# Attention values of a row tile: high-half matmuls in one run, low-half matmuls in another, with separate signals

## The diff under test

`weigh` is cut into two loops over the four chunks: first all sixteen matmuls of high halves, then all sixteen of low halves. The one count `probsT_used` becomes two, `highs_used` and `lows_used`, each raised once per chunk. ScalarE's rounding waits for `highs_used`, GpSimd's and VectorE's subtractions wait for `lows_used` besides what they waited for, and what follows the whole tile waits for `lows_used`.

```diff
--- before.py
+++ after.py
@@ -130,7 +130,8 @@
         last_transposed = sem("last_transposed")
         last_hi_ready = sem("last_hi_ready")
         last_split = sem("last_split")
-        probsT_used = sem("probsT_used")
+        highs_used = sem("highs_used")
+        lows_used = sem("lows_used")
         pv_lo_ready = sem("pv_lo_ready")
         pv_rest_ready = sem("pv_rest_ready")
         pv_sum_ready = sem("pv_sum_ready")
@@ -272,7 +273,10 @@
                                         ALU.subtract).then_inc(yT_split, 1)
 
             def split_probsT(l, t, j):
-                pool.wait_ge(probsT_hi_ready, C * (l * T + t) + j + 1)
+                g = l * T + t
+                pool.wait_ge(probsT_hi_ready, C * g + j + 1)
+                if not (isinstance(t, int) and g == 0):
+                    pool.wait_ge(lows_used, C * (g - 1) + j + 1)
                 nc.gpsimd.tensor_tensor(probsT_lo[:, j, :], probsT[:, j, :], probsT_hi[:, j, :].bitcast(F32),
                                         ALU.subtract).then_inc(probsT_split, 1)
 
@@ -396,7 +400,7 @@
 
             def scale_pv_lo(l, t, b):
                 g = l * T + t
-                act.wait_ge(probsT_used, C * (g + 1))
+                act.wait_ge(lows_used, C * (g + 1))
                 act.wait_ge(inv_sum_ready, g + 1)
                 if not (isinstance(t, int) and g < 2):
                     act.wait_ge(pv_sum_ready, g - 1)
@@ -409,7 +413,7 @@
                 if isinstance(t, int) and g == 0:
                     act.wait_ge(m_ready, L)
                 else:
-                    act.wait_ge(probsT_used, C * (g - 1) + j + 1)
+                    act.wait_ge(highs_used, C * (g - 1) + j + 1)
                     act.wait_ge(probsT_split, C * (g - 1) + j + 1)
                 nc.scalar.copy(probsT_hi[:, j, :], probsT[:, j, :]).then_inc(probsT_hi_ready, 1)
 
@@ -422,7 +426,8 @@
 
             def round_last(j):
                 act.wait_ge(last_transposed, j + 1)
-                act.wait_ge(probsT_used, C * (LAST - 1) + j + 1)
+                act.wait_ge(highs_used, C * (LAST - 1) + j + 1)
+                act.wait_ge(probsT_split, C * (LAST - 1) + j + 1)
                 nc.scalar.copy(probsT_hi[:, j, :], scores[:, j, :]).then_inc(last_hi_ready, 1)
 
             def exponentials(l, s, b):
@@ -611,6 +616,7 @@
 
             def rest_of_last(j):
                 dve.wait_ge(last_hi_ready, j + 1)
+                dve.wait_ge(lows_used, C * (LAST - 1) + j + 1)
                 nc.vector.tensor_tensor(probsT_lo[:, j, :], scores[:, j, :], probsT_hi[:, j, :].bitcast(F32),
                                         ALU.subtract).then_inc(last_split, 1)
 
@@ -655,7 +661,7 @@
             def last_tile():
                 t, b = T - 1, 1
                 g = (L - 1) * T + t
-                dve.wait_ge(probsT_used, C * (g + 1))
+                dve.wait_ge(lows_used, C * (g + 1))
                 nc.vector.scalar_tensor_tensor(out=pv_sum[:, b, :], in0=pv[:, b, 0:D],
                                                scalar=inv_sum[:, b:b + 1], in1=x_all[:, L - 1, t, :],
                                                op0=ALU.mult, op1=ALU.add).then_inc(pv_sum_ready, 1)
@@ -905,14 +911,15 @@
                         pe.wait_ge(last_hi_ready, j + 1)
                     if isinstance(t, int) and t == 0 and j == C - 1:
                         pe.wait_ge(wh_split, (l + 1) * U)
-                    first, final = j == 0, j == C - 1
                     for i in range(JB):
                         m, hi = j * JB + i, probsT_hi[:, j, i * P:(i + 1) * P]
                         if whole:
-                            nc.tensor.matmul(pv[:, b, :], hi, wh[:, m, :], start=first and i == 0, stop=False)
+                            mm = nc.tensor.matmul(pv[:, b, :], hi, wh[:, m, :], start=m == 0, stop=False)
                         else:
-                            nc.tensor.matmul(pv[:, b, 0:D], hi, wh[:, m, 0:D], start=first and i == 0, stop=False)
-                            nc.tensor.matmul(pv[:, b, 0:D], hi, wh[:, m, D:2 * D], start=False, stop=False)
+                            nc.tensor.matmul(pv[:, b, 0:D], hi, wh[:, m, 0:D], start=m == 0, stop=False)
+                            mm = nc.tensor.matmul(pv[:, b, 0:D], hi, wh[:, m, D:2 * D], start=False, stop=False)
+                    mm.then_inc(highs_used, 1)
+                for j in range(C):
                     if whole:
                         pe.wait_ge(probsT_split, C * g + j + 1)
                     else:
@@ -920,8 +927,8 @@
                     for i in range(JB):
                         m, lo = j * JB + i, probsT_lo[:, j, i * P:(i + 1) * P]
                         mm = nc.tensor.matmul(pv[:, b, 0:D], lo, wh[:, m, 0:D], start=False,
-                                              stop=final and i == JB - 1)
-                    mm.then_inc(probsT_used, 1)
+                                              stop=m == T - 1)
+                    mm.then_inc(lows_used, 1)
 
             pe.wait_ge(consts_ready, 2)
             for _ in range(WARM_UP):
```

## The program it belongs to

```python
def _gat_layer(x, W, adj):
    proj = x @ W                              # 2048 x 512
    Wh, Ws = jnp.split(proj, 2, axis=-1)
    scores = Wh @ Ws.T                        # 2048 x 2048
    a = jax.nn.softmax(scores, axis=-1) * adj
    out = a @ Wh                              # the values
    return jax.nn.leaky_relu(out + x, 0.01)

y = x
for l in range(2):
    y = _gat_layer(y, W_stack[l], adj)
return _layernorm(x + y, axis=-1)
```

## Baseline

| what | value |
|---|---|
| device time, median of 3 runs | 438.73 us (438.71 to 438.87) |
| device time of the profiled execution | 437.71 us |
| its span, from the first to the last instruction | 435.8 us |
| busy: PE / PE weight load / VectorE / ScalarE / GpSimd | 97% / 82% / 80% / 49% / 59% |
| 95 to 205 us (row tiles of the first layer): PE busy, waits of the weight loads | 110.00 of 110 us, none |
| 250 to 385 us (row tiles of the second layer): PE busy, waits of the low halves' weight loads for GpSimd | 133.27 of 135 us, 5.7 us in 14 waits |

### One profiled run, no edit

One profiled execution on the slowest core, in us unless ns is written; L12 is line 12 of the kernel. 1 busy time (PEld: TensorE's weight loads), 2 busy tenths in 40 slices (PEclk: granted clock), 3 DMA queues, 4 the chain that ended last, 5 costly groups with the idle time before them and its releaser, 6 DMA issues.

```text
span 435.8 us, 8059 instructions
## 1 busy us (share of the span) xinstructions
PE 423.8 (97%) x2234; PEld 358.7 (82%) x2234; DVE 346.6 (80%) x626; ACT 213.7 (49%) x507; POOL 258.9 (59%) x273
## 2 busy tenths in 40 slices
PE   8999999999999999999999999999999999999994
PEld 7888888888888888888888878787888888888774
DVE  3635799989898888898544678999999999999965
ACT  4523465555454545545423355545555555555550
POOL 2110166656565656664641025888889989888882
PEclk9999999999999999999999999999999999999999
DMA  8402767676666666766400276657666666676401
GB/s 287 195 0 60 208 188 205 182 199 186 199 186 199 184 200 184 202 182 193 134 0 2 66 211 185 196 178 211 198 203 192 203 193 202 194 202 190 121 12 38
DMA packets 33399, 71.62 MB, mean 164 GB/s; under 512 B 8800, under 2 KB 12896, under 8 KB 29280
## 3 DMA queue, kind: packets, MB, share of 16 engines
q1 hardware_dynamic: 27424, 63.20, 48.4%
q10 hardware_dynamic: 5952, 8.13, 7.4%
HBM read 36.70 MB, written 2.10 MB: 89 GB/s over the span
## 4 chain that ended last, share of the span: by engine, by line
PE 52%; DVE 17%; POOL 12%; issue 8%; ACTq 4%; ACT 3%; DMA 1%; DVEq 1%; POOLq 1%; SPq 0%
PE pv L912 13%; DVE probs L589 10%; POOL probsT_lo L276 7%; PE scores L881 7%; PE scores L882 7%; PE scores L880 7%; PE pv L922 7%; ACTq L447 3%; POOL resid L286 2%; PE scores L858 2%; POOL pv_lo L281 2%; DVE bank_max L570 2%; PE scores L860 2%; PE scores L859 2%; DVE probsT L606 1%
## 5 line engine op out<-in xcount | busy, mean ns | idle before, releaser
L276 POOL TENSOR_TENSOR probsT_lo<-probsT,probsT_hi 128x512 fp32r<-128x512 f32 x124 | 168.4, 1385 | 3.9 <-ACT probsT_hi L414 3.9
L912 PE MATMUL pv<-wh,probsT_hi 128*128 128x512 f32 x496 | 135.0, 394 | 0.4 <-ACT probsT_hi L414 0.3
L589 DVE TENSOR_TENSOR probs<-probs,adj_sb 128x512 f32<-128x512 f32 x128 | 109.9, 905 | 19.4 <-ACT probs L434 17.2
L434 ACT ACTIVATE probs<-scores,neg_max 128x512 f32<-128x512 f32 x128 | 86.4, 688 | 75.6 <-DVE neg_max L575 75.2
L271 POOL TENSOR_TENSOR yT_lo<-yT,yT_hi 128x256 fp32r<-128x256 f32 x32 | 23.7, 741 | 131.9 <-ACT yT_hi L395 131.9
L880 PE MATMUL scores<-keys_hi,yT_hi 128*128 128x512 f32 x256 | 100.3, 392 | 1.0 <-ACT probs L434 1.0
L881 PE MATMUL scores<-keys_lo,yT_hi 128*128 128x512 f32 x256 | 100.0, 391 | 0.0
L882 PE MATMUL scores<-keys_hi,yT_lo 128*128 128x512 f32 x256 | 99.9, 390 | 0.0
L912 PEld LDWEIGHTS pv<-wh,probsT_hi 128*128 128x128 f32 x496 | 86.6, 189 | 13.7 <-issue 0.8
L922 PEld LDWEIGHTS pv<-wh,probsT_lo 128*128 128x128 f32 x512 | 76.3, 188 | 18.8 <-POOL probsT_lo L276 9.6
L570 DVE TENSOR_REDUCE bank_max<-scores 128x1 f32<-128x512 f32 x128 | 84.9, 683 | 7.6 <-PE scores L882 7.2
(11 more groups left out here) (85 smaller groups left out, 376.8 us busy)
## 6 DMA issues: line engine op xcount, KB each, us to landing
adj_sb<-in_adj_dram SPq DMA_DIRECT2D x32, 1024.0 KB, 5.2
moved<-probs SPq DMA_DIRECT2D x372, 64.0 KB, 2.0
moved<-probs ACTq DMA_DIRECT2D x124, 64.0 KB, 2.3
out_dram<-normed SPq DMA_DIRECT2D x16, 128.0 KB, 4.9
moved<-in_L_gnn_W_stack_dram SPq DMA_DIRECT2D x2, 512.0 KB, 6.3
x_all<-in_x_dram SPq DMA_DIRECT2D x2, 512.0 KB, 5.9
x_all<-in_x_dram SPq DMA_DIRECT2D x1, 768.0 KB, 8.1
x_all<-in_x_dram SPq DMA_DIRECT2D x1, 256.0 KB, 2.9
```

Of the source, the lines that this page charges most:

```text
L276: nc.gpsimd.tensor_tensor(probsT_lo[:, j, :], probsT[:, j, :], probsT_hi[:, j, :].bitcast(F32), ALU.subtract).then_inc(probsT_split, 1)
L434: nc.scalar.activation(probs[:, c * BANK:(c + 1) * BANK], scores[:, c, :], ACT.Exp, bias=neg_max[:, b:b + 1], accum_out=bank_sum[:, b, c:c ...
L589: nc.vector.tensor_tensor(chunk, chunk, allowed, ALU.mult).then_inc(masked, 1)
L912: nc.tensor.matmul(pv[:, b, :], hi, wh[:, m, :], start=first and i == 0, stop=False)
```

## On the chip

The edit hardly moved the run time (-0.27%).

| | before | after |
|---|---|---|
| device time, median of 12 runs each | 438.80 us | 437.67 us |
| ratio after / before, 95% interval | | 0.9973 (0.9961 to 0.9985) |
| device time of the profiled execution | 437.71 us | 437.05 us |
| its span | 435.8 us | 435.2 us |
| busy: PE / PE weight load | 97% / 82% | 97% / 83% |

The kernel became 0.27% faster, 1.1 to 1.2 us, with an interval of 0.15 to 0.39% (0.7 to 1.7 us). That is about half of the 2.1 us that were forecast.

What follows compares the result with a forecast made beforehand. TensorE was taken to bound the first layer and the stretch between layers, and a loop of masks, ScalarE's queue and GpSimd the second layer's row tiles. 1.0 + 0.5 + 0.6 = 2.1 us off 438.73 gave 436.6 us, range 435.2 to 438.2.

Steps and rivals of the forecast that it cites:

- The switches of width: First layer's tiles: gathering each kind of matmul saves three 0.02 us switches a tile, about 1.0 us over sixteen tiles.
- The change of layer: Between the layers: TensorE's 0.29 us wait for the first low chunk goes, 0.5 us with the switches around it.
- The last tile: Very last tile: TensorE's 0.51 us wait for VectorE's remainder goes, 0.6 us with the switches around it.
- The second layer: Second layer's row tiles: chain bypasses TensorE, 5.7 us of low-half waits only gather before the last chunk; counted as nothing.
- The rival that was named: GpSimd's four subtractions per tile, second layer: added waits at 0.06 us lose 3.4 us, giving 440.0 us; slower by over 0.2%: 0.08.

## Review

### Why the forecast was right in direction and nearly twice too large

**The main cause.** Putting the high halves in one run and the low halves in another makes TensorE's matmul stream shorter and frees it of some waits: 0.80 us in twelve row tiles of the first layer, 0.45 us over the change of layer, 0.78 us in the last tile, by the two traces. Against that, the first row tile of the first layer became 1.44 us longer (5.87 to 7.31 us), because the run of high halves needs the last remainder of `wh` (the values matrix) earlier and TensorE stands 1.50 us for it. The kernel went from 438.80 to 437.67 us, 1.1 to 1.2 us faster where 2.1 us were forecast. With the old order kept in each layer's first tile alone it took 436.50 us beside 438.60 us, 2.2 us faster (1.6 to 2.9): the stall is the main part of what was missing.

**The switches of width (right in size, three tiles counted twice).** The forecast read that the first four 512-column matmuls behind 256-column ones take 0.93 us instead of 0.91, saved three such switches a tile, and had 0.06 us a tile, 1.0 us over the sixteen tiles of the first layer. The traces show 0.067 us a tile, 0.05 us of it in the values and 0.02 us in the scores behind them, which the forecast didn't see. But the last three of the sixteen tiles lie at the change of layer, where the forecast counted their switches again: its two terms came to 1.5 us, and the same two stretches gained 0.80 + 0.45 = 1.25 us. The change in the first layer's tiles 1 to 15 alone was 1.3 us faster (ratio 0.9970, 0.9950 to 0.9991), which holds this and the next term.

**The change of layer (right).** TensorE stood 0.29 us for the first low chunk before and doesn't after. The forecast had 0.5 us with the switches around the wait, the traces 0.45 us with the three tiles there.

**The last tile (right in the trace, not shown in the times).** The forecast had 0.6 us: the wait of 0.51 us for VectorE's remainder and switches of width. The last tile has no switches of width, since all its matmuls have 256 columns. What it had was a low chunk 0.66 us late (due at 424.28 us, started at 424.94 us) and 0.11 us behind it, and both are gone. Before, VectorE took the last values when TensorE released them, after 0.83 us of idling; after, it takes them right behind its own work. VectorE's timeline, before and then after:

```profile
430.04 0.48 DVE L659 SCALAR_TENSOR_TENSOR pv_sum<-pv,inv_sum,x_all 128x256 f32<-128x256 f32 x1 [0.83 <-PE pv L922]
```

```profile
429.11 0.17 DVE L652 BATCH_NORM_AGGREGATE mean_var<-stats 128x2 f32<-128x6 f32 x1
429.34 0.48 DVE L665 SCALAR_TENSOR_TENSOR pv_sum<-pv,inv_sum,x_all 128x256 f32<-128x256 f32 x1
```

From the start of the last tile but one to VectorE's last instruction all four profiled kernels with the new order in the last two tiles took 15.61 to 15.63 us, and all four with the old order 16.39 to 16.42 us. The new order in those two tiles alone, however, gave a ratio of 1.0003 (0.9987 to 1.0018), so the times don't show the 0.78 us and leave room only for 0.6 us or less.

**The step that failed: a wait that was left out of the sum.** The forecast followed what the new order postpones, the low halves, and not what it brings forward. The last high chunk is due 2.7 us into a tile (three runs of 0.91 us) instead of 4.5 us (58.77 - 54.30). In a layer's first tile it alone waits for the last remainder of `wh`. That remainder was done about 0.3 us ahead of need before (it started at 57.80 us, took 0.68 us, and the matmuls began at 58.77 us); after, need fell 1.5 us ahead of it. VectorE does it behind four maxima that take 2.46 us together. The Trainium skill says on the page "TensorE: Matmul & The Clock Gate", in the table at its head, that VectorE's queue is strictly first in, first out; the trace agrees: the maxima ran first although TensorE was standing still for what came behind them. With the remainder moved ahead of the maxima the first tile took 5.57 us, and the wait was gone; 1.11 us of that came back in the second tile as a wait for GpSimd, and that kernel took 437.36 us beside 439.15 us (ratio 0.9956, 0.9940 to 0.9973).

**The second layer (right, and it hid the second stall).** The forecast counted nothing for its row tiles since their chain doesn't pass through TensorE. Over ten of them, from 301.4 to 416.9 us, the distance between the two kernels changed by 0.02 us. For the same reason the second wait for `wh`, 1.27 us of TensorE's time, cost nothing. In the kernel before, TensorE stood in the tile behind it for GpSimd's remainders; in the kernel after they were there when it came. The timeline, before and then after:

```profile
276.06 0.74 PE L922 MATMUL pv<-wh,probsT_lo 128*128 128x256 f32 x4 [0.27 <-POOL probsT_lo L276]
...
277.76 0.54 PEld L922 LDWEIGHTS pv<-wh,probsT_lo 128*128 128x128 f32 x4 [0.47 <-POOL probsT_lo L276]
```

```profile
277.17 2.09 PE L929 MATMUL pv<-wh,probsT_lo 128*128 128x256 f32 x16
```

From the second layer's first values over two tiles it is 17.89 us before, 17.88 us after, and 17.93 us with the old order in the first tiles, where the stall is gone. The chain from 260 to 312 us of the kernel after still has no line of PE among its largest:

```profile
by line: issue 25.1%; DVE probs L594 20.3%; POOL probsT_lo L280 15.0%; ACTq L452 7.4%; POOL resid L290 5.7%; DVE bank_max L575 4.6%; POOL pv_lo L285 3.5%; DVE probsT L611 3.4%; ACT yT_hi L399 3.2%; DVE stats L644 2.5%; POOL yT_lo L272 2.2%;
```

**The rival that was named (wrong).** More waits on GpSimd, at 0.06 us apiece, a price for which no row was given, were to cost 3.4 us. The old order with all new signals had a ratio of 1.0008 (0.9996 to 1.0019), so at most 0.8 us. GpSimd's 56 subtractions between 255 and 415 us took 78.8 us in both, with 1.2 us of idle time before them in both. The added waits cost nothing that the trace shows.

**What stays open.** The traced steps of the change sum to 1.44 - 0.80 - 0.45 - 0.78 = -0.59 us, the medians to -1.1 us with an interval of -0.7 to -1.7 us. Two steps between the profiled executions are not the change's: the start of the program (+0.58 us) and one DMA issue of ScalarE (-0.66 us). Whether the remaining half microsecond is such scatter was not settled, and neither was why the new order in the last two tiles alone gained 0.8 us in its trace and nothing in its times.

The Trainium skill's page "Perfetto Trace Analysis", section "Identifying the Most-Contended Engine", calls matmul busy share a poor measure of distance from the limit. This case agrees: PE was 97% busy before and after, while 0.067 us a tile came from starts closing up and 2.6 us of new idle time went in.

### What to carry to other kernels

When instructions are regrouped, list for each input when it is now first needed: what the new order postpones gains slack, but what it brings forward may run into a wait, above all in the first pass of a loop, whose extra inputs (here the last piece of a matrix) have no slack that the steady state would show. Cure such a wait where it costs least: leaving the first tile in its old order brought 2.2 us in all, while moving the producer ahead on its own engine took the wait away but delayed the next tile by 1.1 us. Count a stretch in one term of the sum only. Ask also which stretch lets a gain or a stall through: the same stall cost 1.44 us in a stretch bound by TensorE and nothing in one bound by other engines.

### What the runs showed of the hardware

- A 512-column matmul behind a run of 256-column ones is a little late: four take 0.93 us instead of 0.91 us. The lateness doesn't grow with the number of narrow matmuls: behind four of them the next scores took 5.48 us (109.93 - 104.45), behind sixteen 5.47 us (111.69 - 106.22). Within a run, 256-column matmuls keep 0.12 us from start to start over sixteen (117.23 - 115.31 = 1.92 us). The granted clock was full in both.
- The issue of one DMA of 64 KB from ScalarE's queue took 1.21 us in the profiled execution before and 0.56 us in that of after, at the same place of the second layer, and with it the loop that binds there came 0.66 us sooner. It isn't the order of the matmuls: the three issues of that step took 1.98 us in four of the eight profiled kernels and 2.63 to 3.29 us in the other four, and each order of that tile is among both. Here are both, from the chain of waits, before and then after:

```profile
290.88 1.21 ACTq L447
```

```profile
291.62 0.56 ACTq L452
```

- So a single pair of profiled executions differs by more than half a microsecond for causes outside the change; a term of that size is read from intervals between the same instructions, not from the spans.
